# Expert passes: low part waited for at the third down product, shared gate and up in one chunk

**Trace summary.** One profiled execution on the slowest core, in us unless ns is written; L12 is line 12 of the kernel. 1 busy time (PEld: TensorE's weight loads), 2 busy tenths in 40 slices (PEclk: granted clock), 3 DMA queues, 4 the chain that ended last, 5 costly groups with the idle time before them and its releaser, 6 DMA issues. The chain is left out here.

```text
span 1756.7 us, 25930 instructions
## 1 busy us (share of the span) xinstructions
PE 1628.4 (93%) x8360; PEld 1157.5 (66%) x8360; DVE 1272.1 (72%) x3851; ACT 1024.7 (58%) x1734; POOL 817.7 (47%) x766
## 2 busy tenths in 40 slices
PE   5999879899999999997999999999998979999998
PEld 3777645555555555554777767777767867777776
DVE  6777658788778878864777867777766876777765
ACT  4666416666666676665666656555546655555554
POOL 2666611414332431321566656555574524555555
PEclk9999959999999999999999999999999999999999
DMA  4332111111111111101333341111200002111130
GB/s 150 98 98 85 64 33 35 21 21 26 25 30 21 26 26 29 25 7 42 106 113 111 95 142 49 49 49 50 79 18 1 1 12 86 55 55 61 56 96 19
DMA packets 58248, 95.03 MB, mean 54 GB/s; under 512 B 9312, under 2 KB 17120, under 8 KB 58112
## 3 DMA queue, kind: packets, MB, share of 16 engines
q1 hardware_dynamic: 56000, 91.07, 18.2%
q10 hardware_dynamic: 2112, 2.30, 0.4%
HBM read 76.76 MB, written 2.88 MB: 45 GB/s over the span
## 5 line engine op out<-in xcount | busy, mean ns | idle before, releaser
L697 DVE TENSOR_TENSOR big<-banks,big 128x512 f32<-128x512 f32 x384 | 264.5, 689 | 201.4 <-ACT banks L634 163.8
L1169 ACT ACTIVATE big<-banks 128x1024 f32<-128x1024 f32 (+3 forms) x384 | 301.6, 811 | 161.7 <-PE banks L1075 156.2
L634 ACT ACTIVATE banks<-banks 128x512 f32<-128x512 f32 x384 | 224.0, 583 | 276.3 <-PE banks L577 271.1
L707 DVE TENSOR_TENSOR big<-big,banks 128x512 f32<-128x512 f32 x400 | 274.9, 687 | 30.0 <-PE banks L580 16.9
L1056 PE MATMUL banks<-arena 128*128 128x512 f32 (+3 forms) x768 | 248.7, 401 | 21.2 <-DVE att_mx L1298 9.4
L1298 DVE CUSTOM_DVE_ANT_0 banks<-banks,att_mask 128x128 f32<-128x128 f32 (+3 forms) x512 | 234.3, 521 | 39.0 <-PE banks L1056 38.5
L1209 POOL TENSOR_SCALAR_AFFINE_SELECT big<-big 128x512 f32<-128x512 f32 x128 | 81.3, 635 | 355.4 <-ACT big L1169 355.4
L667 POOL TENSOR_TENSOR ffn1b_hid_l<-big,ffn1b_hid_h 128x512 fp32r<-128x512 f32 x128 | 165.4, 1292 | 128.5 <-ACT ffn1b_hid_h L639 128.5
L667 POOL TENSOR_TENSOR ffn1a_hid_l<-big,ffn1a_hid_h 128x512 fp32r<-128x512 f32 x128 | 165.3, 1291 | 116.6 <-ACT ffn1a_hid_h L639 116.6
L1075 PE MATMUL banks<-arena 128*128 128x512 f32 (+3 forms) x768 | 205.9, 354 | 12.1 <-ACT big L1169 12.0
L577 PE MATMUL banks<-xh,arena 128*128 128x512 f32 x512 | 208.0, 406 | 8.2 <-PEq L1465 6.8
(11 more groups left out here) (260 smaller groups left out, 3210.2 us busy)
## 6 DMA issues: line engine op xcount, KB each, us to landing
big<-weight_rows SPq DMA_DIRECT2D x256, 128.0 KB, 3.0
big<-weight_rows SPq DMA_DIRECT2D x128, 256.0 KB, 4.2
arena<-att_parts SPq DMA_DIRECT2D x16, 384.0 KB
arena<-att_parts SPq DMA_DIRECT2D x128, 48.0 KB
w_raw<-in_ffn_w_dram SPq DMA_DIRECT2D x12, 256.0 KB, 3.0
out_dram<-x SPq DMA_DIRECT2D x8, 256.0 KB, 2.3
setup_raw<-in_ffn_w_dram SPq DMA_DIRECT2D x3, 576.0 KB, 7.1
gau_angle<-in_consts_dram SPq DMA_DIRECT2D x2, 512.0 KB, 7.3
```

The lines of the kernel that those rows point to most:

```text
L634: act.activation(gate if c < NSCALED else sil, gate, ACT.Silu).then_inc(silu_done, 1)
L697: dve.tensor_tensor(scl[:, num % 2, :], gate_ps[:, num % NB, :], share[:, c // PER, :], ALU.mult)\
L707: dve.tensor_tensor(hid[:, num % NH, :], scl[:, num % 2, :] if c < NSCALED else sil, up_ps[:, num % NB, :], ALU.mult).then_inc(hidden, 1)
L1169: act.activation(probs[:, unit % NPROB, 2 * pair:2 * pair + 2, 0:c], score_ps[:, pair, :, 0:c], ACT.Exp, scale=SCALE).then_inc(exped, 1)
```

**Timings so far.**

- time, median of 3 runs: 1759.25 us (1756.91 to 1759.9)
- the profiled execution's own time: 1760.0 us
- its span: 1756.7 us
- TensorE (PE) busy: 1628.4 us, 93%
- VectorE (DVE) busy: 1272.1 us, 72%
- ScalarE (ACT) busy: 1024.7 us, 58%
- GpSimd (POOL) busy: 817.7 us, 47%

**Computes.**

```python
def _L0_ffn_ref(x, gate_w, gate_bias, w1, w2, w3, ws1, ws2, ws3):
    ...                                   # comb: sigmoid weights of the 4 chosen experts of 16
    h1 = jnp.einsum('td,eid->tei', xf, w1)
    h3 = jnp.einsum('td,eid->tei', xf, w3)
    h = jax.nn.silu(h1) * h3
    y = jnp.einsum('tei,edi,te->td', h, w2, comb)
    z = jax.nn.silu(xf @ ws1.T) * (xf @ ws3.T) @ ws2.T
    return (y + z).reshape(Bx, Sx, D)
def _L1_ffn_ref(x, router_w, w_gate, w_up, w_down):
    ...                                   # combine: weights of the 2 chosen experts of 8
    g = jnp.einsum('nd,ehd->neh', xf, w_gate)
    u = jnp.einsum('nd,ehd->neh', xf, w_up)
    h = jax.nn.silu(g) * u
    y = jnp.einsum('neh,edh->ned', h, w_down)
    out = jnp.einsum('ned,ne->nd', y, combine)
    return out.reshape(Bb, Tt, D)
x = L0_attn_x                             # (4, 1024, 128)
x = x + 0.5 * _L0_ffn_ref(_layernorm(x, axis=-1), ...)
x = x + _L0_attn_ref(_layernorm(x, axis=-1), ...)
x = x + 0.5 * _L0_ffn_ref(_layernorm(x, axis=-1), ...)
x = x + 0.5 * _L1_ffn_ref(_layernorm(x, axis=-1), ...)
x = x + _L1_attn_ref(_layernorm(x, axis=-1), ...)
x = x + 0.5 * _L1_ffn_ref(_layernorm(x, axis=-1), ...)
```

**Change tried.** The down projection waits for the high part before its first product and for the low part before its third, where it waited for the low part before the first. In layer 0 the last chunk's weights hold the shared expert's gate columns (64) followed by its up columns (64), so that one triple of products gives both. Silu reads partitions 0 to 63 of that bank and writes 64 to 127; VectorE multiplies with partitions 64 to 127 of the same bank; the down projection contracts these 64 rows alone. VectorE waits for the up product in the scaled chunks only.

```diff
--- before.py
+++ after.py
@@ -477,6 +477,11 @@
     SLOTS, PER, NSCALED, HALVES = r.SLOTS, r.PER, r.NSCALED, r.HALVES
     LAG = 2
     NB, NH = 3, 3
+    SHARED = slice(P - I0, P)
+
+    def held(c):
+
+        return slice(0, P) if c < NSCALED else SHARED
 
     if first:
         slot = dict(stats=0, aggr=1, rstd=1, norm=3, norm2=4, turn=8, xh=8, xl=8, logit=1, lout=1, lturn=2, tanh=2, r1=2,
@@ -576,6 +581,8 @@
                 for m, (w, xx) in enumerate(((gate_h, xh_sb), (gate_h, xl_sb), (gate_l, xh_sb))):
                     mm = pe.matmul(gate_ps[:, num % NB, :], w[:, ws], xx[:, g % 2, :], start=m == 0, stop=m == 2)
                 mm.then_inc(gate_done, 1)
+                if c >= NSCALED:
+                    return
                 for m, (w, xx) in enumerate(((up_h, xh_sb), (up_h, xl_sb), (up_l, xh_sb))):
                     mm = pe.matmul(up_ps[:, num % NB, :], w[:, ws], xx[:, g % 2, :], start=m == 0, stop=m == 2)
                 mm.then_inc(up_done, 1)
@@ -585,10 +592,12 @@
                 ws = slice(c * P, (c + 1) * P)
                 if c == 0:
                     at_least(pe, y_out, g)
+                at = held(c)
+                pe.wait_ge(high_cut, num + 1)
+                pe.matmul(y_ps, down_h[at, ws], hid_h[at, num % NH, :], start=c == 0, stop=False)
+                pe.matmul(y_ps, down_l[at, ws], hid_h[at, num % NH, :], start=False, stop=False)
                 pe.wait_ge(low_cut, num + 1)
-                pe.matmul(y_ps, down_h[:, ws], hid_h[:, num % NH, :], start=c == 0, stop=False)
-                pe.matmul(y_ps, down_l[:, ws], hid_h[:, num % NH, :], start=False, stop=False)
-                pe.matmul(y_ps, down_h[:, ws], hid_l[:, num % NH, :], start=False, stop=c == NC - 1)\
+                pe.matmul(y_ps, down_h[at, ws], hid_l[at, num % NH, :], start=False, stop=c == NC - 1)\
                     .then_inc(down_done, 1)
 
             def yturn(g):
@@ -631,7 +640,10 @@
                 num = g * NC + c
                 act.wait_ge(gate_done, num + 1)
                 gate = gate_ps[:, num % NB, :]
-                act.activation(gate if c < NSCALED else sil, gate, ACT.Silu).then_inc(silu_done, 1)
+                if c < NSCALED:
+                    act.activation(gate, gate, ACT.Silu).then_inc(silu_done, 1)
+                else:
+                    act.activation(sil[SHARED], gate[0:I0], ACT.Silu).then_inc(silu_done, 1)
 
             def high(num):
                 act.wait_ge(hidden, num + 1)
@@ -702,10 +714,15 @@
                 num = g * NC + c
                 if c >= NSCALED:
                     dve.wait_ge(silu_done, num + 1)
-                dve.wait_ge(up_done, num + 1)
+                else:
+                    dve.wait_ge(up_done, g * NSCALED + c + 1)
                 at_least(dve, low_cut, num - NH + 1)
-                dve.tensor_tensor(hid[:, num % NH, :], scl[:, num % 2, :] if c < NSCALED else sil,
-                                  up_ps[:, num % NB, :], ALU.mult).then_inc(hidden, 1)
+                if c < NSCALED:
+                    dve.tensor_tensor(hid[:, num % NH, :], scl[:, num % 2, :], up_ps[:, num % NB, :], ALU.mult)\
+                       .then_inc(hidden, 1)
+                else:
+                    dve.tensor_tensor(hid[SHARED, num % NH, :], sil[SHARED], gate_ps[SHARED, num % NB, :], ALU.mult)\
+                       .then_inc(hidden, 1)
 
             for h in range(g0, end):
                 for c in range(NC):
@@ -1931,9 +1948,11 @@
     made = {name: get(name) for name in _PLAIN}
     made["consts"] = constants()
 
-    inner = [np.concatenate([get(f"L0_ffn_w{n}").reshape(E0 * I0, D).T, get(f"L0_ffn_ws{n}").T], axis=1) for n in (1, 3)]
+    inner = [get(f"L0_ffn_w{n}").reshape(E0 * I0, D).T for n in (1, 3)]
+    inner[0] = np.concatenate([inner[0], get("L0_ffn_ws1").T, get("L0_ffn_ws3").T], axis=1)
     down = get("L0_ffn_w2").transpose(0, 2, 1).reshape(C0 - 1, P, D).transpose(1, 0, 2).reshape(P, (C0 - 1) * D)
-    down = np.concatenate([down, wide(get("L0_ffn_ws2").T, D)], axis=1)
+    shared = np.concatenate([np.zeros((P - I0, D), down.dtype), get("L0_ffn_ws2").T], axis=0)
+    down = np.concatenate([down, shared], axis=1)
     made["ffn0_w"] = np.stack([wide(inner[0], C0 * P), wide(inner[1], C0 * P), down], axis=1)
     made["ffn0_router"] = wide(get("L0_ffn_gate_w").T, P)
```

**Forecast.** The prediction took TensorE to bound the expert passes. From 1759 us it took 11 us for dropped products and 12 us for the moved wait, giving 1736 us; likeliest 1737 us, range 1728 to 1749 us.

**Outcome.** Run time went down by 1.5%.

The changed kernel takes 1730.8 us (median of 4 runs, 1729.8 to 1732.79) against 1758.08 us for the kernel before beside it (1756.34 to 1759.9): ratio 0.9846, 95% interval 0.9829 to 0.9863, or 27 us less.

What follows compares the result with a forecast made beforehand.

Steps and rivals of the forecast that it cites:

- TensorE bounds the expert passes, so what leaves its queue leaves the end.: Expert passes, 860 to 880 us: TensorE busy 19.52 of 20 us, so work leaving its queue should leave the end time.
- The shared chunk loses three products in 16 groups: 11 us.: Shared expert's chunk: three up products dropped in each of 16 token groups, at 0.23 us each, gain 11 us.
- The work after the turn of x is timed from TensorE's own transposes and moves forward with it.: Work after the turn of x: follows TensorE's transposes forward, so all 11 us of dropped products count.
- TensorE waited 29.3 us in 57 cases; capped at 0.46 us and thinned for clusters, 12 us.: First down product's low-part wait: two products now run inside it, hiding some 0.46 us a case; 12 us counted.
- A cluster gives its 0.46 us once.: Waits clustered behind VectorE's routing steps: each cluster gives 0.46 us once, so about 21 us is counted as 12 us.
- The down projection over half the rows is given no gain.: Shared chunk's down projection: contracts half the rows but streams the same 512 columns, so no gain is counted.
- The way to the other side, a blocked weight load before every third product, 0.1 us in 400 chunks,: Wait before the third down product delays its weight load: costs 40 us, time ends at 1776 us; chance of slower 0.03.

**Why the prediction was right in its total and wrong in its parts.**

The forecast was 1737 us, 1728 to 1749; measured are 1730.8 us. The direction and the range hold. The sum was "11 us from dropped products, 12 us from the moved wait": the products that fall away by packing the shared expert's gate and up into one chunk, and the wait for the low part moved from the first to the third down product. By themselves the packing gave nothing and the wait 25 us, and the packing on top of the wait about 3 us. One term was some 8 us too high and the other 13 us too low. That the total came out near is therefore in part luck.

**The main cause of the gain: in layer 1, where TensorE is the bound, the wait for the low part hardly stops it any more.** With the wait moved alone the kernel took 1734.3 us against 1759.45 us before, 25 us less. From the first to the last low part the two layer 1 passes took 588.5 us before and 567.8 us with that move alone. With the wait moved half as far, to the second down product, they took 575.8 us.

**"TensorE bounds the expert passes, so what leaves its queue leaves the end."** True of layer 1: there the time lost at the product that waits for the low part and at the one behind it (start to start, less the usual 0.23 us) fell by 20.4 us, from 26.6 to 6.2 us, and with both parts the passes got 20.4 us shorter. It failed in layer 0. It rested on a stretch in which TensorE was busy for 19.52 of 20 us, and being busy for 98% does not say that the next 0.7 us can go: in each group the next stop stands ready at two places, the down products of chunk 6 and those of chunk 0.

**"The shared chunk loses three products in 16 groups: 11 us."** This step failed. The products did go, but the packing alone left the time at 1759.9 us against 1759.45 us (ratio 0.9989 to 1.0013). TensorE came 0.70 us earlier to the down products of chunk 6, in the same slot, and waited there for their low part: the time lost at them rose from 2.5 to 12.0 us in 14 groups, where 9.8 us of products had gone. That low part comes late because VectorE has the last routing steps and the sum of y and x ahead of chunk 6's product. The sum was tested: with both parts in and the sum made for a quarter of its columns, VectorE went on 0.40 us earlier in most groups, the wait fell from 10.9 to 6.7 us in 14 groups and the layer 0 passes got 3.1 us shorter. The share of the routing steps is read from the order of VectorE's work and not shown by a run. Only with the wait at the third product did packing give something, 1734.3 to 1730.8 us; these come from separate sets of runs, but the layer 0 passes agree, 357.8 to 354.7 us. Why it gives these 3 us and not more or less, no run isolates.

**"The work after the turn of x is timed from TensorE's own transposes and moves forward with it."** This is the sentence that let the 11 us through. It looked at what follows the shared chunk, and not at what its slot ends with, products whose low part comes from two slots back.

**"TensorE waited 29.3 us in 57 cases; capped at 0.46 us and thinned for clusters, 12 us."** The mechanism was right; the size was off by a factor of two, 12 us counted and 25 us measured with the wait moved alone. (The listed waits, each capped at 0.46 us, sum to 22.5 us; the prediction had about 21 and then took 12.) The list of waits counts a stop from the modelled end of a product, 0.39 us after its start, though the next could start after 0.23 us; so each stop is shown 0.16 us too short, and those under that are not listed at all. The product behind a stopped one comes late too, by 0.11 us in the lines below. A stop in layer 1 of the kernel before, TensorE and its weight loads in order of time:

```profile
1122.95 0.40 PE L580 MATMUL banks<-xh,arena 128*128 128x512 f32 x1
...
1123.69 0.19 PEld L589 LDWEIGHTS banks<-ffn1a_hid_h,arena 128*128 128x128 f32 x1 [0.77 <-POOL ffn1a_hid_l L667]
1123.69 0.50 PE L589 MATMUL banks<-ffn1a_hid_h,arena 128*128 128x512 f32 x1 [0.34 <-POOL ffn1a_hid_l L667]
...
1124.03 0.40 PE L590 MATMUL banks<-ffn1a_hid_h,arena 128*128 128x512 f32 x1
```

Lost are 0.74 - 0.23 = 0.51 us and then 0.34 - 0.23 = 0.11 us, 0.62 us where the list shows 0.34. The weight load's own line (PEld) has 0.77 us, and over the layer 1 chunks the loss is that figure less about 0.17 us: 65 stopped loads of 0.23 us lose 0.07 us on average, and 43 of 0.63 us lose 0.46 us. The list of the weight loads' waits would have been the better place to look. Before:

```profile
PEld banks L589 <- POOL ffn1b_hid_l L667: 26.5, 76, 1.6
PEld banks L589 <- POOL ffn1a_hid_l L667: 26.5, 67, 1.3
```

After:

```profile
PEld banks L600 <- POOL ffn1a_hid_l L679: 7.2, 12, 1.1
...
PEld banks L600 <- POOL ffn1b_hid_l L679: 5.9, 13, 1.1
```

53.0 us in 143 cases became 13.1 us in 25. Less 0.17 us a case this is 28.7 and 8.9 us, about 20 us of difference, which is the 20.4 us that layer 1 gained. TensorE's own list had 9.9 us there.

**"A cluster gives its 0.46 us once."** This thinning fits layer 0: moving the wait alone gave 3.7 us there, though the time lost at the down products had summed to 31.9 us, and moving it to the second product gave 4.8 us. In layer 1 it fails. Without the last three chunks of each pass, 43 long stops of a weight load (0.63 us on average), several in each group, lost 20.0 us before and 5.6 us after, and 65 short ones (0.23 us) lost 4.2 us before and none after.

**"The down projection over half the rows is given no gain."** It cost something: four steps of 0.33 us instead of 0.23 us a group. That loss is covered by the next wait, at chunk 0's down products, where TensorE waits for ScalarE to copy the last group's y out: with all 128 rows contracted the steps are 0.23 us again and the time is 1730.0 us against 1730.8 us, the same.

**The way to the other side, a blocked weight load before every third product, 0.1 us in 400 chunks,** did not occur. In the 229 layer 1 chunks (without the last three of each pass) in which the load was not stopped for 0.15 us or more, the loss averages zero.

**What to carry to other kernels.**

A wait belongs at the first instruction that reads what is waited for, and in a stretch that TensorE bounds it is priced by the weight load's wait less a constant (here 0.17 us), not by TensorE's idle time in the list. Before you count products taken out of one slot as a gain, look at the next thing that TensorE waits for in that same slot and how early it is ready. When two parts of a change shorten the same path, time each alone: here they gave 1.4% and nothing, and 1.5% together.

**What the runs showed of the hardware.**

A change between 128 and 64 contracted rows costs TensorE. The weight load of the first product of the other shape started with that product (166.50 us) and not during the one before, and the first two steps on either side took 0.33 us instead of 0.23 us, 0.4 us for one excursion; with 128 rows throughout all were 0.23 us. The Trainium skill, page "TensorEngine Tiling (Array Packing)", section "Key Properties", says that changing the tiling mode drains the TensorE; this trace fits that, with 0.1 us a step as the price here. The 64-row products themselves ran at the same 0.23 us a product.

A short stop of a weight load cost next to nothing: in layer 1 before, 29 loads that were stopped for 0.15 to 0.2 us lost 0.01 us each. VectorE's sum from PSUM kept the next operation waiting for 0.61 us at 512 columns and, in 10 of 12 groups, for 0.21 us at 128; the profile shows the two as busy for 0.69 and 0.29 us, so a cut saves the difference, 0.40 us.
